# Transformer layer on one core: the order of the bias-band matmuls, of ScalarE's evictions and of VectorE's reciprocals is changed

## The chip, the cores and the metric

The kernel runs on one core of one Trainium2 chip. The metric is the device time of one execution in microseconds (us), as the median of several runs.

## The reference

One layer on x of shape (1, 2048, 128), all in float32: a mixture-of-experts block, attention with a learned bias by distance, and the same mixture-of-experts block again.

```python
x = x + 0.5 * ffn(layernorm(x), ...)
x = x + attention(layernorm(x), ...)
x = x + 0.5 * ffn(layernorm(x), ...)
```

The attention cuts the 2048 rows into blocks of T = 128 queries and keys by the distance d: a key counts only where 0 <= d < 128. There are 16 heads of 64 columns.

```python
R = (X @ Wr + br)                        # 10 numbers per head and row
extra = einsum('bhtn,ntp->bhtp', R, D)   # bias by distance, from b_nd
logits = Q @ K.T / sqrt(64) + mask + extra
A = softmax(logits) @ V
out = A @ Wproj + bproj
```

The block `ffn` chooses 2 of 8 experts for every row by a softmax of router logits; an expert is silu(x Wg + bg) * (x Wu + bu), times Wo.

## The kernel before

Five engines run five instruction streams of their own, written out by hand, each in its program's order; they meet only at semaphores (`wait_ge`, `then_inc`). What stands first in a stream and waits holds all that stands behind it on that engine. TensorE's order is in the block `tensor` (from L1390), ScalarE's in `scalar` (L716), VectorE's in `vector` (L962), GpSimd's in `gpsimd` (L547) and SyncE's, which issues the transfers, in `sync` (L393).

The first expert block runs first, then attention in four groups g = 0 to 3 of 512 rows, then the second expert block. Parts of the expert blocks' routing, gathering, normalising and scattering are threaded through the attention groups. A group has two stages.

**The projection stage** (`qkv(g)`, L1577 on TensorE, L836 on ScalarE, L1203 on VectorE). `qk(g, i)` is a product of three matmuls with 512 columns for one pair of heads: i = 0 to 7 gives K, i = 8 to 15 gives Q, in PSUM bank i % 4; ScalarE takes out those with i % 4 in 0, 1 and VectorE those with i % 4 in 2, 3 (`qk_out`). `r_mm(g, q)` gives R for four heads, taken out by both (`r_out`). `project(g-1, 3)` (L1671) is the output projection of the last 128 rows of the group before: 8 matmuls that are written as 16 instructions, into the bank `misc`; VectorE adds it to x (`z_add`, L1169).

**The bias bands.** `e_mm(g, q)` (L1543) is one matmul of 512 columns that gives the bias of four heads for a block of 128 queries, into `misc`. ScalarE copies it to one of two buffers `es` (`e_out`, L807); in group 0 the first four are VectorE's, which adds a mask (`e_masked`, L1195). SyncE stores `es` to device memory in two transfers (`store_e`, L476 and L477), with rows that are one element longer than the buffer's, and loads it back as `wide` (`load_band`, L485), so that the bias stands shifted by one column a row. There are 16 bands in a group, four ahead of attention and then one in each step, for the step after the fourth next. The bank `misc` has one user at a time: `claim` (L1399) waits until the user before, by the list `USES` (L131 to L143), is out of it. And `e_out(g, q)` waits until the band before the last is stored (`skew_stored`, L809), since it writes over that buffer; the store of the band q - 2 is meant.

**The attention stage** (`attention(g)`, L1679, L863, L1245 and L611). Its 18 steps s = 0 to 17 are a software pipeline; a step has 4 (query block, head) tiles, in two pairs p = 2s and 2s + 1.

1. TensorE: `scores(g, s)` (L1620), 16 small matmuls.
2. VectorE: four operations (L1267) add the bias from `wide` and take the row's minimum; the `memset` of L1263 stands ahead of the four.
3. ScalarE: four exponentials (L891), each with its row's sum.
4. VectorE: `recip` (L1241, instruction L1243), one per pair.
5. GpSimd: one multiplication per pair (L635), in the order of the pairs.
6. TensorE: two steps later (LAG = 2) three transposes per pair (`pt`, L1634); VectorE copies them out (`pt_out`, L1235, instruction L1239).
7. TensorE: the product with V in two halves, `av(g, u, 0)` in step u + 2 and `av(g, u, 1)` in step u + 3; ScalarE takes it out (`av_out`, L858, instruction L860) in step u + 3. `av(g, u, 0)` waits for the copies of both pairs and for `av_out` of the tile group before.

TensorE's order within a step s is: the transposes of step s - 2, the band s + 4, `av(s-3, 1)`, `scores(s)`, `av(s-2, 0)`, and then in some steps one other thing: `project` (in steps `z_steps`: 6, 12 and 15; in group 3 they are 6, 11 and 15), the transposes of a normalised block, router logits. In a step after such a one, and in steps 0 and 1, the band comes later: `late(g, s)` (L127) is true, TensorE's `e_mm` stands behind `scores(s)`, and ScalarE's `e_out` behind the first exponential. In groups 1 and 2 the steps 7, 9 and 11 are late, in groups 0 and 3 the step 7.

VectorE has in some steps other work between its four operations and the next step's copies: `combine` (L1156) in steps 2, 4, 6 and 8 of groups 0 to 2, statistics for a normalisation (`stats`) in step `stats_step(g)` (3, in group 3: 8) and in step 9, and routing (`route_b`). ScalarE has `normalise` (L722), two blocks in each of two steps: steps 5 and 6 in groups 1 and 2 (10 and 11 in group 3), and 11 and 12 in groups 0 to 2. GpSimd has gathers and scatters between its multiplications, and the reciprocal root of a normalisation.

Of the kernel before, what the change touches and what calls it, by code (L numbers as in the profile page):

```python
# [132 lines left out]
for _g in range(NGROUP):  # L133
    for _s in range(NQ + LAG):
        if _s + 4 < NQ:
            USES.append(("e", _g, _s + 4))
        USES += step_uses(_g, _s)
    if _g + 1 < NGROUP:
        USES += [("e", _g + 1, 0), ("e", _g + 1, 1)]
    USES.append(("z", _g, 3))  # L140
    if _g + 1 < NGROUP:
        USES += [("e", _g + 1, 2), ("e", _g + 1, 3)]
# [43 lines left out]
def macaron(nc, x_in, wq, bq, wk, wv, wproj, bproj, wr, br, brev, wrt, wg, bg, wu, bu, wo, bo, out):  # L186
    with ExitStack() as ctx:
# [528 lines left out]
        def _(act):  # L716
# [119 lines left out]
            def qkv(g):  # L836
# [5 lines left out]
                r_out(g, 0)  # L842
                r_out(g, 1)
                r_out(g, 2)
                if g:
                    e_out(g, 0)
                r_out(g, 3)
                if g:
                    e_out(g, 1)
                qk_out(g, 8)  # L850
                qk_out(g, 9)
                if g:
                    e_out(g, 2)
                    e_out(g, 3)
# [8 lines left out]
            def attention(g):  # L863
                for s in range(NQ + LAG):
# [4 lines left out]
                    if s < NQ:  # L869
                        if s == 0:  # L870
                            nc.scalar.activation(warm[:, :], epst[:, 0:1], ACT.Exp)
                            e_out(g, 4)
                            v_out(g, 0)
                        if s > LAG:
                            av_out(g, s - LAG - 1)
                        if s + 4 < NQ and not late(g, s):
                            e_out(g, s + 4)
                        if s - T_STEP in (2, 3) and g + 1 < NGROUP:
                            half = s - T_STEP - 2
                            normalise(f"t{g + 1}", range(2 * half, 2 * half + 2))  # L880
                        if s - stats_step(g) in (2, 3) and g >= 1:
                            half = s - stats_step(g) - 2
                            normalise(f"x{3 + g}", range(2 * half, 2 * half + 2))
                        for i in range(4):
# [9 lines left out]
                            if (s == 1 and i == 1) or (s >= 2 and s + 4 < NQ and late(g, s) and i == 0):  # L894
                                e_out(g, s + 4)
                    if s == logits_step(g) + 1 and g >= 1:
# [65 lines left out]
        def _(dve):  # L962
# [240 lines left out]
            def qkv(g):  # L1203
# [8 lines left out]
                if g == 0:  # L1212
                    e_masked(0)
# [4 lines left out]
                else:  # L1218
                    e_masked(1)
                    e_masked(2)  # L1220
                qk_out(g, 10)
                qk_out(g, 11)
                if g == 0:
                    e_masked(3)
# [20 lines left out]
            def attention(g):  # L1245
                for s in range(NQ + LAG):
                    for k in range(2):
                        if s >= LAG:
                            pt_out(g, 2 * (s - LAG) + k)
# [564 lines left out]
```

## Time and profile before

| what | us |
|---|---|
| median of 3 runs | 589.95 |
| lowest and highest | 587.07, 596.17 |
| the profiled execution, device time | 589.95 |
| its span, first to last instruction | 588.2 |
| attention groups with their projections | about 140 to 466 of the span |
| TensorE's granted clock, mean | 0.954 of full |

The profile is of one execution on the core. The span leaves out some 1.7 us around the instructions. All starts below are in us from the span's start, and "L" with a number is a line of the kernel.

### The profile page before, as it was taken

How to read it: one execution, taken by the hardware profiler on the slowest of the kernel's cores; microseconds unless marked ns; L12 is line 12 of the kernel's file. 1: busy time of each engine (PE TensorE's matmuls, PEld its weight loads, DVE VectorE, ACT ScalarE, POOL GpSimd, SP SyncE). 2: the span in 40 equal slices, each digit the busy share in tenths (PEclk: the TensorE clock that was granted, in tenths of full speed). 3: DMA queues.
4: the chain of work that ended last, by engine and by line, in shares of the span. 5: the costliest groups of instructions: out<-in, count | busy, mean ns of one | idle time of the engine just before them, and what ended most of it. 6: DMA issues, size and time to landing. Idle time of an engine off the chain costs nothing.

```text
span 588.2 us, 16238 instructions
## 1 busy us (share of the span) xinstructions
PE 503.1 (86%) x5369; PEld 399.4 (68%) x5369; DVE 408.6 (69%) x1599; ACT 354.1 (60%) x1060; POOL 274.1 (47%) x350
## 2 busy tenths in 40 slices
PE   3769479998999999999799998899989689999960
PEld 3447368887667777667677676677767578788850
DVE  5778536874778764788945878875776857866862
ACT  5435347664587755688645888446877438566630
POOL 7465606511066650477520776411877432126725
PEclk9969869998999999999999999999999979999995
DMA  8563356313587703787306777116875113234432
GB/s 268 192 187 101 111 142 188 99 52 108 139 215 188 207 12 78 184 208 190 90 11 154 186 193 187 32 30 173 220 199 164 47 32 95 71 104 129 127 104 71
DMA packets 113617, 77.76 MB, mean 132 GB/s; under 512 B 9664, under 2 KB 110048, under 8 KB 113536
## 3 DMA queue, kind: packets, MB, share of 16 engines
q1 hardware_dynamic: 109440, 68.32, 43.0%
q0 software_dynamic: 4096, 8.40, 5.3%
q8 instruction: 46, 0.75, 0.5%
q14 instruction: 35, 0.29, 0.2%
HBM read 42.58 MB, written 34.11 MB: 130 GB/s over the span
## 4 chain that ended last, share of the span: by engine, by line
PE 49%; DVE 20%; issue 12%; POOL 8%; ACT 7%; DMA 3%; SPq 0%; POOLq 0%; DVEq 0%; ACTq 0%
PE bank L1676 6%; PE av_banks L1667 4%; POOL xs L570 4%; ACT work L891 4%; PE bank L1639 3%; DVE work L1267 3%; PE bank L1395 3%; DVE work L1239 3%; PE bank L1502 3%; PE bank L1397 3%; PE bank L1396 3%; PE bank L1490 3%; PE bank L1487 3%; PE bank L1488 2%; PE av_banks L1525 2%
## 5 line engine op out<-in xcount | busy, mean ns | idle before, releaser
L635 POOL TENSOR_TENSOR work<-work,rsum 128x384 f32<-128x384 f32 x128 | 103.6, 826 | 152.4 <-DVE rsum L1243 151.5
L891 ACT ACTIVATE work<-work,nmx 128x192 f32<-128x192 f32 x256 | 113.4, 445 | 27.7 <-DVE nmx L1267 23.5
L1239 DVE COPY work<-bank 128x384 f32<-128x384 f32 x128 | 69.1, 546 | 31.2 <-PE bank L1639 30.3
L595 POOL DMA_INDIRECT wide<-ys,idx x64 | 62.0, 969 | 55.9 <-PE bank L1490 21.6
L1667 PEld LDWEIGHTS av_banks<-work,vt 64*64 64x64 f32 x2048 | 55.7, 132 | 45.5 <-DVE work L1239 23.9
L1267 DVE CUSTOM_DVE_ANT_0 work<-bank,wide 128x192 f32<-128x192 f32 x256 | 76.0, 352 | 14.5 <-issue 13.3
L1667 PE MATMUL av_banks<-work,vt 64*64 64x128 f32 (+1 forms) x2048 | 71.9, 255 | 14.1 <-DVE work L1239 10.3
L1639 PE MATMUL bank<-ident,work 128*128 128x128 f32 x384 | 59.4, 282 | 6.5 <-POOL work L635 4.7
L777 ACT ACTIVATE work<-bank 128x256 f32<-128x256 f32 x99 | 37.9, 383 | 30.6 <-PE bank L1490 26.4
L1630 PE MATMUL bank<-kt,qt 64*64 64x192 f32 x1024 | 53.9, 325 | 0.9 <-DVE qt L1186 0.9
L570 POOL DMA_INDIRECT xs<-xn,idx x32 | 31.7, 992 | 48.5 <-PE bank L1490 30.1
L1639 PEld LDWEIGHTS bank<-ident,work 128*128 128x128 f32 x384 | 41.7, 141 | 16.5 <-POOL work L635 9.2
L1127 DVE TENSOR_TENSOR work<-bank,work 128x256 f32<-128x256 f32 x99 | 41.2, 417 | 16.7 <-ACT work L777 15.0
L891 ACT ACTIVATION_READ_ACCUMULATOR work<-work,nmx 128x1 f32 x256 | 48.3, 188 | 0.0
L1487 PE MATMUL bank<-w_all,xth 128*128 x99 | 45.8, 462 | 2.2 <-ACT xth L771 2.0
L570 POOL DMA_INDIRECT xs<-wide,idx x32 | 32.2, 1006 | 28.6 <-issue 19.1
L811 ACT ACTIVATE es<-bank 128x512 f32<-128x512 f32 x60 | 35.3, 588 | 15.4 <-PE bank L1546 14.4
L791 ACT ACTIVATE work<-av_banks 128x256 f32<-128x256 f32 (+1 forms) x52 | 19.5, 374 | 39.3 <-PE av_banks L1525 39.3
L1490 PE MATMUL bank<-w_all,xtl 128*128 x99 | 41.0, 414 | 1.9 <-DVE xtl L1119 1.7
L860 ACT ACTIVATE qt<-av_banks 128x256 f32<-128x256 f32 x64 | 24.0, 375 | 29.2 <-PE av_banks L1667 29.2
L1488 PE MATMUL bank<-w_all,xth 128*128 x99 | 40.0, 404 | 0.0
L1132 DVE TENSOR_TENSOR rs<-bank,rs 128x512 fp32r<-128x512 f32 (+1 forms) x52 | 34.3, 660 | 5.8 <-ACT rs L784 4.1
(244 smaller groups left out, 1229.2 us busy)
## 6 DMA issues: line engine op xcount, KB each, us to landing
wide<-skew SPq DMA_DIRECT2D x64, 384.0 KB, 4.6
skew<-es SPq DMA_DIRECT2D x128, 128.0 KB
es<-xs SPq DMA_DIRECT2D x47, 128.0 KB, 2.5
ys<-work SPq DMA_DIRECT2D x47, 128.0 KB
xs<-work SPq DMA_DIRECT2D x1, 1984.0 KB, 7.6
xs<-work SPq DMA_DIRECT2D x2, 960.0 KB, 6.2
skew<-kt SPq DMA_DIRECT2D x4, 384.0 KB, 3.3
x<-in_L_attn_X SPq DMA_DIRECT2D x4, 256.0 KB, 3.8
```

The source lines that it names most:

```text
L570: nc.gpsimd.indirect_dma_start(out=xs[buf], out_offset=bass.IndirectOffsetOnAxis(ap=idx[:, k, b:b + 1], axis=0), in_=src, in_offset=None). ...
L595: nc.gpsimd.indirect_dma_start(out=dst, out_offset=None, in_=ys[SEGS[r][2]], in_offset=bass.IndirectOffsetOnAxis(ap=idx[:, k, b:b + 1], ax ...
L635: nc.gpsimd.tensor_tensor(pn_s[p % 4].rearrange("p (h c) -> p h c", h=2), ex_s[p % 4].rearrange("p (h c) -> p h c", h=2), ri, ALU.mult).th ...
L891: nc.scalar.activation(ex_s[n // 2 % 4][:, WIN * (i % 2):WIN * (i % 2) + WIN], lg_s[n % 8], ACT.Exp, bias=nmx[:, n:n + 1], scale=-1.0, acc ...
L1239: v.tensor_copy(pt_s[p % 4], ptb[p % 2][:, 0:2 * WIN]).then_inc(pt_done, 1)
L1267: v.tensor_tensor_reduce(out=lg_s[n % 8], in0=bank[(2 * s + i % 2) % SCORE_BANKS][:, 256 * (i // 2):256 * (i // 2) + WIN], in1=wide[:, s % ...
L1487: mm(o, hi, weights(n, 0, 512), start=True, stop=False)
L1488: mm(o, hi, weights(n, 512, 512), start=False, stop=False)
L1490: mm(o, lo, weights(n, 0, 512), start=False, stop=True).then_inc(gu_full, 1)
L1630: ins = mm(bank[(2 * s + half) % SCORE_BANKS][o:o + HALF, 256 * jj:256 * jj + WIN], qt[r, j, c:c + HALF], kt[r, j, c:c + WIN], start=True, ...
L1639: ins = nc.tensor.transpose(ptb[p % 2][:, P * k:P * k + P], pn_s[p % 4][:, P * k:P * k + P], ident[:, :])
L1667: ins = mm(dst, vt[r, block, P * j + 64 * hh:P * j + 64 * hh + 64], moving, start=(both and run == 0), stop=(not both and run == 1))
```

## The change

Nothing is computed in another way, and no instruction is added or taken away. Five things move:

1. Projections, TensorE: the four bands leave their places behind `r_mm(2)`, `qk(7)`, `qk(9)` and `qk(11)`. `project(g-1, 3)` comes first, and then `e_mm(0), qk(8), e_mm(1), qk(9), e_mm(2), qk(10), e_mm(3), qk(11)`. `USES` follows.
2. Projections, ScalarE: `e_out(q)` and `qk_out(8 + q)` stand in the same order; for group 0, VectorE's `e_masked(q)` likewise.
3. Attention, ScalarE: in steps that are not late `e_out(g, s+4)` stands ahead of `av_out`, not behind it.
4. Attention, ScalarE: `normalise` stands behind the step's exponentials, not ahead of them.
5. Attention, VectorE: the reciprocal of a step's first pair leaves the next step (it stood behind that step's first copy) and stands in the same step, right behind the four operations; the reciprocal of the second pair stands where the first's was.

```diff
--- before.py
+++ after.py
@@ -135,11 +135,9 @@
         if _s + 4 < NQ:
             USES.append(("e", _g, _s + 4))
         USES += step_uses(_g, _s)
-    if _g + 1 < NGROUP:
-        USES += [("e", _g + 1, 0), ("e", _g + 1, 1)]
     USES.append(("z", _g, 3))
     if _g + 1 < NGROUP:
-        USES += [("e", _g + 1, 2), ("e", _g + 1, 3)]
+        USES += [("e", _g + 1, q) for q in range(4)]
 USES += [("x", 7), ("r", 7), ("p", 4)]
 
 
@@ -839,19 +837,13 @@
                     act.wait_ge(bq_scaled, 1)
                     for i in (0, 1, 4, 5):
                         qk_out(g, i)
-                r_out(g, 0)
-                r_out(g, 1)
-                r_out(g, 2)
-                if g:
-                    e_out(g, 0)
-                r_out(g, 3)
-                if g:
-                    e_out(g, 1)
-                qk_out(g, 8)
-                qk_out(g, 9)
-                if g:
-                    e_out(g, 2)
-                    e_out(g, 3)
+                for q in range(4):
+                    r_out(g, q)
+                for q in range(4):
+                    if g:
+                        e_out(g, q)
+                    if q < 2:
+                        qk_out(g, 8 + q)
                 qk_out(g, 12)
                 qk_out(g, 13)
 
@@ -871,16 +863,10 @@
                             nc.scalar.activation(warm[:, :], epst[:, 0:1], ACT.Exp)
                             e_out(g, 4)
                             v_out(g, 0)
+                        if s + 4 < NQ and not late(g, s):
+                            e_out(g, s + 4)
                         if s > LAG:
                             av_out(g, s - LAG - 1)
-                        if s + 4 < NQ and not late(g, s):
-                            e_out(g, s + 4)
-                        if s - T_STEP in (2, 3) and g + 1 < NGROUP:
-                            half = s - T_STEP - 2
-                            normalise(f"t{g + 1}", range(2 * half, 2 * half + 2))
-                        if s - stats_step(g) in (2, 3) and g >= 1:
-                            half = s - stats_step(g) - 2
-                            normalise(f"x{3 + g}", range(2 * half, 2 * half + 2))
                         for i in range(4):
                             if (s, i) in ((0, 2), (1, 1), (1, 3)):
                                 v_out(g, 3 if s == 0 else 4 if i == 1 else 7)
@@ -893,6 +879,12 @@
                                                  accum_out=sums[:, n:n + 1]).then_inc(p_ready, 1)
                             if (s == 1 and i == 1) or (s >= 2 and s + 4 < NQ and late(g, s) and i == 0):
                                 e_out(g, s + 4)
+                    if s - T_STEP in (2, 3) and g + 1 < NGROUP:
+                        half = s - T_STEP - 2
+                        normalise(f"t{g + 1}", range(2 * half, 2 * half + 2))
+                    if s - stats_step(g) in (2, 3) and g >= 1:
+                        half = s - stats_step(g) - 2
+                        normalise(f"x{3 + g}", range(2 * half, 2 * half + 2))
                     if s == logits_step(g) + 1 and g >= 1:
                         route_exp(1 + g)
                     if s >= NQ:
@@ -1209,19 +1201,15 @@
                 qk_out(g, 3)
                 qk_out(g, 6)
                 r_out(g, 2)
-                if g == 0:
-                    e_masked(0)
                 r_out(g, 3)
                 qk_out(g, 7)
                 if g:
                     z_add(g - 1, 3)
-                else:
-                    e_masked(1)
-                    e_masked(2)
-                qk_out(g, 10)
-                qk_out(g, 11)
-                if g == 0:
-                    e_masked(3)
+                for q in range(4):
+                    if g == 0:
+                        e_masked(q)
+                    if q >= 2:
+                        qk_out(g, 8 + q)
                 qk_out(g, 14)
                 qk_out(g, 15)
 
@@ -1244,11 +1232,12 @@
 
             def attention(g):
                 for s in range(NQ + LAG):
-                    for k in range(2):
-                        if s >= LAG:
-                            pt_out(g, 2 * (s - LAG) + k)
-                        if 1 <= s <= NQ:
-                            recip(g, 2 * (s - 1) + k)
+                    if s >= LAG:
+                        pt_out(g, 2 * (s - LAG))
+                    if 1 <= s <= NQ:
+                        recip(g, 2 * s - 1)
+                    if s >= LAG:
+                        pt_out(g, 2 * (s - LAG) + 1)
                     if s == X_STEP + 1 and g + 1 < NGROUP:
                         x_lo(g + 1)
                     if s - 1 in z_steps(g):
@@ -1271,6 +1260,7 @@
                                                    accum_out=nmx[:, n:n + 1]).then_inc(l_ready, 1)
                         if s < 2:
                             v_out(g, (1, 5)[s])
+                        recip(g, 2 * s)
                         if s < 2:
                             v_out(g, (2, 6)[s])
                         if s in COMBINE_STEPS and g + 1 < NGROUP:
@@ -1570,10 +1560,6 @@
                     pe.wait_ge(hl_ready, RUN1[1])
                 three(ptb[q % 2][:, :], r_hi[:, q, :], r_lo[:, q, :], xh[:, :], xl[:, :]).then_inc(rs_full, 1)
 
-            def band(g, q):
-                pe.wait_ge(rs_lo, g * 4 + q + 1)
-                e_mm(g, q)
-
             def qkv(g):
                 if g == 0:
                     pe.wait_ge(misc_done, USE["t", 0] + 1)
@@ -1587,18 +1573,14 @@
                 qk(g, 3)
                 qk(g, 6)
                 r_mm(g, 2)
-                band(g, 0)
                 r_mm(g, 3)
                 qk(g, 7)
-                band(g, 1)
                 if g:
                     project(g - 1, 3)
-                qk(g, 8)
-                qk(g, 9)
-                band(g, 2)
-                qk(g, 10)
-                qk(g, 11)
-                band(g, 3)
+                for q in range(4):
+                    pe.wait_ge(rs_lo, g * 4 + q + 1)
+                    e_mm(g, q)
+                    qk(g, 8 + q)
                 for i in range(12, NQK):
                     qk(g, i)
```

## Rows read from the trace of the kernel before

**Rows 1.** The page, part 1: busy us, share of the span, instructions per engine.
```profile
PE 503.1 (86%) x5369; PEld 399.4 (68%) x5369; DVE 408.6 (69%) x1599; ACT 354.1 (60%) x1060; POOL 274.1 (47%) x350
```
**Rows 2.** Table by windows: start:end, length, busy per engine, PEclk, DMA share, GB/s.
```profile
158.00:215.00 57.00, 53.34 (x880) 40.23 (x876) 43.28 (x229) 43.81 (x162) 34.87 (x43) 1.00 0.66 171
215.00:238.00 23.00, 22.02 (x171) 16.77 (x170) 10.52 (x19) 11.12 (x20) 3.63 (x4) 1.00 0.34 79
...
440.00:443.00 3.00, 1.40 (x23) 1.03 (x23) 1.67 (x11) 2.79 (x11) 2.80 (x4) 1.00 0.77 219
```
**Rows 3.** The waits: engine and line waited for, us in total, times, longest.
```profile
POOL work L635 <- DVE rsum L1243: 151.5, 52, 22.5
```
**Rows 4.** Timeline, projections of group 1: start, length, engine, line, [idle, releaser].
```profile
227.03 0.39 PE L1546 MATMUL bank<-b_mix,rs 128*128 128x512 f32 x1
...
227.51 0.60 ACT L811 ACTIVATE es<-bank 128x512 f32<-128x512 f32 x1
...
228.16 2.05 PE L1676 MATMUL bank<-wp_s,qt 128*128 128x128 f32 x16 [0.75 <-ACT es L811]
...
230.32 0.29 DVE L1173 TENSOR_TENSOR x<-bank,x 128x128 f32<-128x128 f32 x1 [1.45 <-PE bank L1676]
...
233.06 0.39 PE L1546 MATMUL bank<-b_mix,rs 128*128 128x512 f32 x1
...
237.18 0.88 PE L1630 MATMUL bank<-kt,qt 64*64 64x192 f32 x16 [0.24 <-DVE qt L1186]
```
**Rows 5.** Timeline of VectorE, projections of group 0.
```profile
148.70 0.69 DVE L1199 TENSOR_TENSOR es<-bank,work 128x512 f32<-128x512 f32 x1
...
152.83 0.69 DVE L1199 TENSOR_TENSOR es<-bank,work 128x512 f32<-128x512 f32 x1 [1.21 <-DMA skew<-es]
```
**Rows 6.** Timeline of SyncE's queue, projections of group 0.
```profile
150.13 0.62 SPq L477 DMA_DIRECT2D skew<-es  x1
```
**Rows 7.** The page, part 6: KB each, median us from issue to landing.
```profile
wide<-skew SPq DMA_DIRECT2D x64, 384.0 KB, 4.6
```
**Rows 8.** One line: the memset that opens each of the 64 attention steps.
```profile
L1263 DVE MEMSET gate<- x64: 59/59/59, 159.0 to 460.0; 128x1 f32 x64
```
**Rows 9.** Timeline of group 1, attention steps 3 to 5.
```profile
250.30 0.35 DVE L1267 CUSTOM_DVE_ANT_0 work<-bank,wide 128x192 f32<-128x192 f32 x1
...
251.21 0.44 ACT L891 ACTIVATE work<-work,nmx 128x192 f32<-128x192 f32 x1
...
251.42 0.28 DVE L980 BATCH_NORM_STATS2 st<-x 128x6 f32<-128x128 f32 x1
...
251.56 0.19 ACT L891 ACTIVATION_READ_ACCUMULATOR work<-work,nmx 128x1 f32 x1
...
253.06 0.15 DVE L1243 RECIPROCAL rsum<-sums 128x2 f32<-128x2 f32 x1
...
253.36 1.61 POOL L635 TENSOR_TENSOR work<-work,rsum 128x384 f32<-128x384 f32 x2 [0.63 <-DVE rsum L1243]
...
255.03 0.55 PE L1639 MATMUL bank<-ident,work 128*128 128x128 f32 x3 [0.24 <-POOL work L635]
...
257.04 0.35 DVE L1267 CUSTOM_DVE_ANT_0 work<-bank,wide 128x192 f32<-128x192 f32 x1 [0.46 <-issue]
```
**Rows 10.** Timeline of group 1, the turn to step 6, and the start of step 7.
```profile
259.21 0.45 ACT L891 ACTIVATE work<-work,nmx 128x192 f32<-128x192 f32 x1
...
259.70 0.38 ACT L860 ACTIVATE qt<-av_banks 128x256 f32<-128x256 f32 x1
...
259.99 0.59 ACT L811 ACTIVATE es<-bank 128x512 f32<-128x512 f32 x1
...
260.23 0.56 PE L1667 MATMUL av_banks<-work,vt 64*64 64x128 f32 x16
...
260.46 0.87 ACT L739 ACTIVATE xn<-x,nmr,rstd 128x127 f32<-128x127 f32 x2
...
264.66 0.35 DVE L1267 CUSTOM_DVE_ANT_0 work<-bank,wide 128x192 f32<-128x192 f32 x1
```

## The prediction

> **What bounds the kernel now.** I read the page first. No engine is full: TensorE is busy for 86% of the span, VectorE for 69%, GpSimd for 47% [rows 1]. A share over the whole span mixes stages, so the table by windows comes next. It shows three kinds of stage: the expert blocks, which the change does not touch; the attention groups, where TensorE is busy 53.3 of 57 us, VectorE 43.3, ScalarE 43.8 and GpSimd 34.9; and the projections, where TensorE alone is full, 22.0 of 23 us [rows 2]. In the projections every pause of TensorE is therefore time. In attention four engines pass a step round, and what ends last changes from step to step. The waits name GpSimd, which sits 151.5 us on reciprocals of VectorE [rows 3]; that looks like the wait to remove, but it is idle time of the engine with the least work, and it costs only where GpSimd's second product ends last. So I went through the timeline, step by step, over the 64 steps that the memset opens [rows 8], and put beside each step's start the end of the scores, of VectorE's previous work and of GpSimd's second product. In 17 steps the second pair of transposes starts within 0.1 us after GpSimd's product (as at 255.03, after 253.36 + 1.61 = 254.97 [rows 9]). In 18 steps VectorE has no pause from one start to the next: steps 2, 4, 8, 9 in group 0; 2, 3, 8, 9, 11, 13 in groups 1 and 2; 8 and 14 in group 3. The others hang on TensorE, above all those with an output projection.
>
> **The projections.** TensorE's work stays the same; its pauses change. Before, in group 1, band 1 is issued at 227.03 and leaves the array's input 0.23 later; `project` waits until 228.16 for ScalarE's copy of that band (227.51 + 0.60): a pause of 0.9 us, which goes [rows 4]. What comes in its place, with the projection some 0.7 + 0.2 + 0.4 us earlier, at 226.8, and its 16 instructions out at 228.85: band 0 must wait until VectorE has added the projection. That took 0.1 + 0.29 us after the last matmul [rows 4], so 0.45 with the signal. Band 0 goes at 229.3, and ScalarE has it out at 230.45 (matmul and signal 0.55, copy 0.6). TensorE has `qk(8)` (three matmuls, 0.70) in between and waits 0.25 for band 1. `qk_out(8)` (0.69) now stands between the two copies on ScalarE, so band 1 is out at 231.75, and band 2 waits 0.4. Then comes the large one. Band 3 needs `misc` free of band 2, and ScalarE's copy of band 2 writes over the buffer of band 0, whose store must have landed. Before, 3 us of other work stood between; now nothing does. In group 0 this wait is there to be read: VectorE had the first band out at 149.39, the second transfer of its store was issued at 150.13, and the third band's copy started at 152.83, waiting for it [rows 5, 6]: 2.7 us after the issue, 3.45 after the copy. Applied to group 1: 230.45 + 3.45 = 233.9, copied by 234.5, band 3 at 234.55, while `qk(10)` was issued by 232.7. TensorE stands 1.8 us. Added 0.45 + 0.25 + 0.4 + 1.8 = 2.9, removed 0.9: +2.0 in each of groups 1 to 3. As a check from the other end: band 3 was issued at 233.06 with 5 products up to the scores at 237.18 [rows 4]; now it is issued at 234.55 with 6, again +2.1. Queued behind ScalarE's waiting copy are `e_out(3)` and `qk_out(12)`; the latter is needed by 236.2 and comes at 236.0 or so. For group 0 the copies are VectorE's: its `e_masked(0)` now stands behind `r_out(3)` and `qk_out(7)` and ends at 150.85, so that band 1 waits 1.5, band 2 0.3, band 3 1.9, against 1.7 of pauses that go: +2.0. Four groups: **+8.0**. Lower bound: the copy of band 2 waits no longer than the shortest that the timeline allows, and everything else stays, 1.2 each or +5; upper bound: the store lands as late as a band's load, 4.6 us after its issue instead of 2.7 [rows 7], +3.9 each or +16, of which I take +11 for the range, since the stores have no load ahead of them in the queue at that point. The shifted band itself must be back for step 0: stored at 233.9, loaded by 238.6 with the 4.6 of [rows 7], needed at about 240.3. It just holds.
>
> The store's price can be set against a rule. The 2.7 us is a row. The Trainium skill (SBUF — State Buffer, The DMA setup-cost knee) puts a transfer at about 2 us fixed, mostly completion, plus its bytes over 436 GB/s, an estimate of 2.3 us for the 128 KB here; by that figure the four stalls together would be 1.6 us shorter. The trace's 2.7 us is used.
>
> **Attention, VectorE.** The reciprocal of the first pair now needs two exponentials of the same step. Step 3 of group 1 starts at 250.30; VectorE is through the four operations at 251.42; the second exponential, 251.21, has its sum at 251.56 + 0.19 = 251.75 [rows 9]. The reciprocal can start at 251.80: VectorE stands 0.36 us (1.50 less 1.12 and signal), and behind it stand `combine`, the statistics and the next copies. In late steps a band's copy (0.48) lies between the first two exponentials: 0.85. Where VectorE has no pause this is paid in full: 14 steps x 0.36 + 4 late ones (9 and 11 in groups 1 and 2) x 0.87 = 8.5, and 0.2 each in three steps with a pause of 0.16 = 0.6. **+9.1**. In steps 0 and 1 other waits of VectorE, for the fourth exponential, cover it.
>
> **Attention, GpSimd.** The gain: the first product leaves the chain. Before, from the first reciprocal (253.06) both products followed in 1.61, until 254.97, and the next but one start came 2.07 later at 257.04 [rows 9]. Now that place in VectorE's order holds the second reciprocal and one product of 0.83 follows: 0.78 less. But the wait of 0.36 and the first reciprocal (0.07 of issue) now stand ahead in the same step: 0.35 is left per two steps. It only gives back what VectorE lost: 1.3 in group 0, 0.6 in each of groups 1 and 2. **-2.5**. In group 3 GpSimd has a scatter and two products in each step and is itself full, so nothing comes back.
>
> **Attention, ScalarE.** Before, at the turn to step 6: last exponential 259.21, `av_out` 259.70 to 260.08, `e_out` 259.99, `av(…, 0)` on TensorE at 260.23 [rows 10]. ScalarE, not the band, was what both waited for, so with `e_out` first (259.99 to 260.46 is 0.47 of issue) `av_out` and with it the product move by 0.47. From one start over ScalarE to that product is then 3.12, from there to the next start 2.87 (0.51 + 0.33 + 2.03): 5.99 for two steps. That lies under VectorE's new pace in groups 1 and 2, but over the 5.6 of steps 2 to 6 of group 3: +0.8, and +0.4 at step 6 of group 0. `normalise` behind the exponentials costs more: in step 5 of groups 1 and 2 its 0.87 us [rows 10] now stand ahead of `av_out` of step 6, and so ahead of the product and the projection behind it. The exponentials start 0.4 earlier, so the product moves by 0.8 + 0.47 - 0.4 = 0.87, with the lateness of step 5 by 1.3, and from it to the start at 264.66 nothing pauses (4.43) [rows 10]; net of what is counted, 1.2 per group: +2.4. **+3.6**. Steps 8 of groups 1 and 2 were held by TensorE within 0.15 us: **-0.3**.
>
> Sum for attention: 9.1 - 2.5 + 3.6 - 0.3 = +9.9; bounds +2 (the waits hide behind TensorE in most steps) and +15. Total 8.0 + 9.9 = **+17.9**. The profiled execution is the median one, 589.95 with a span of 588.2: 607.9.
>
> **Rivals.** (A) GpSimd was the bound and the early reciprocal wins. For it: 151.5 us of waiting [rows 3] and 17 steps that hang on it. If each gave up the whole first product, 0.8, that is -13.6; with the projections' +8.0: 584.3. It decides from where VectorE's own pause (up to 0.9 us in these steps) is larger than the new wait plus what follows; against it, steps with `combine` alternate with them and have no pause. Chance 0.06. (B) The same direction, half the size: the projections cost only 1.4 each because ScalarE's copy of band 2 finds the store landed early, and TensorE's slack hides most of VectorE's waits, +2 to +4: 598. Chance 0.20. (C) The new pauses lower TensorE's clock. The granted clock stood at 1.00, that is 2.4 GHz, even in a stretch with 1.40 of 3 us busy [rows 2], and a pause of 1.8 us is like that one. If the products after the pause ran at 1.2 GHz, some 3 us in each group, +12: 620. Chance 0.04. The Trainium skill (TensorE: Matmul & The Clock Gate, Why this matters for your kernels) warns that pauses between bursts drop the clock; the trace speaks against it here. The forecast keeps 0.70.
>
> **How the numbers follow.** A measurement of this kernel tells about 2% from no change, which is 578.2 to 601.8. The forecast case spans 601 to 614. The range takes in most of B: 597 to 614. Slower by over 2%: most of the forecast case, and C: 0.73. Within: B, the forecast's edge and most of A: 0.24. Faster: 0.03.
>
> **What would show it.** Right: in the projections a pause of TensorE of about 1.8 us ahead of the last band, with ScalarE (group 0: VectorE) waiting for the store; a new wait of the reciprocal on ScalarE, 0.3 to 0.4 us in most steps; L860 later against the step's start, and a longer step 6 in groups 1 and 2; GpSimd's total wait smaller, to no use. Wrong: projections of unchanged length, two-step sums under 6.2 us throughout, or a granted clock under 1.00 between 140 and 466.

## The result, and the profile after

The changed kernel takes 619.65 us (median; 617.05 to 621.32) where the kernel before, run beside it, takes 590.07: a ratio of 1.0515 [1.0453, 1.0579], slower. The forecast was 607.9 with a range of 597 to 614. The direction was right; the time lies outside the range, 29.6 us above before where 17.9 were worked out. The profiled execution after took 615.45 us with a span of 613.3, against 588.2 before.

Two stages hold the difference. Each time below runs between two instructions that both kernels have: "attention" from VectorE's first operation of step 0 to that of step 15, "projections" from the second matmul of a group's third `r_mm` to that first operation of step 0.

| us | group 0 | 1 | 2 | 3 | sum after - before | predicted |
|---|---|---|---|---|---|---|
| attention before | 52.10 | 55.60 | 56.77 | 54.78 | | |
| attention after | 55.32 | 60.51 | 62.08 | 55.94 | +14.6 | +9.9 |
| projections before | 12.50 | 13.18 | 13.17 | 13.18 | | |
| projections after | 16.11 | 15.57 | 17.31 | 16.34 | +13.3 | +8.0 |

Their sum, 27.9, agrees with the medians' 29.6. The span grew by 25.1 only, because the first expert block, which the change does not touch, happened to end some 4 us earlier in this execution (it moves by as much from one profile of this study to the next), and the second one took 1.2 longer. One profile is one execution: the sum for attention came out 1.8 and 3.6 us above before in two kernels below that leave attention as it was (e1 and e6), so a difference of that size between two such sums is not the edit's alone.

The page's first part answers to [rows 1]: as many instructions, hardly more busy time except VectorE's 8 us, and the rest is idle.

```profile
PE 507.2 (83%) x5369; PEld 402.8 (66%) x5369; DVE 416.6 (68%) x1599; ACT 354.0 (58%) x1060; POOL 275.7 (45%) x350
```

The waits answer to [rows 3] (engine and line that waits, what it waits for: us in total, times, longest). The third line is the predicted new wait of the reciprocal on ScalarE; before it was 8.0 us. GpSimd's wait was to shrink from 151.5. It grew, by 17.6, and 14.5 of these lie in the four longest waits, one ahead of each group, while the projections run: 17.1, 21.7, 21.7 and 22.5 us before, 19.9, 24.9, 26.6 and 26.1 after.

```profile
POOL work L633 <- DVE rsum L1231: 169.1, 68, 26.6
...
DVE rsum L1231 <- ACT work L877: 31.2, 85, 0.9
...
ACT es L809 <- DMA skew<-es: 8.9, 6, 2.2
```

**Projections.** The timeline of group 0 (start, length, engine, line, and in brackets the idle time before and what ended it) answers to [rows 5] and, for TensorE, to [rows 4]:

```profile
148.75 0.40 PE L1387 MATMUL bank<-xl,qkv_hi 128*128 128x512 f32 x1
150.27 0.69 DVE L1191 TENSOR_TENSOR es<-bank,work 128x512 f32<-128x512 f32 x1 [2.43 <-DMA skew<-es]
151.10 0.77 PE L1536 MATMUL bank<-b_mix,rs 128*128 128x512 f32 x1 [1.96 <-DVE es L1191]
151.67 0.63 PE L1385 MATMUL av_banks<-xh,qkv_hi 128*128 128x512 f32 x1
152.09 0.63 PE L1386 MATMUL av_banks<-xh,qkv_lo 128*128 128x512 f32 x1
...
154.40 0.40 PE L1386 MATMUL bank<-xh,qkv_lo 128*128 128x512 f32 x1
154.63 0.39 PE L1387 MATMUL bank<-xl,qkv_hi 128*128 128x512 f32 x1
```

The pause before band 3 is there as predicted, 1.96 us for 1.9, with VectorE held by the store. (In groups 1 to 3 it is 1.60, 1.79 and 2.37, with ScalarE held.) But the products behind it are not those of before. They take 0.63 us and start 0.42 apart, where the last two take 0.4 and start 0.23 apart. The table by windows (start:end, length, busy us of each engine, then TensorE's granted clock, DMA share, GB/s) gives the reason, in groups 0, 1 and 2:

```profile
147.00:150.00 3.00, 1.97 (x8) 0.99 (x6) 0.69 (x1) 0.69 (x1) 0.00 (x0) 1.00 0.66 138
150.00:153.00 3.00, 1.90 (x5) 1.54 (x6) 2.04 (x3) 0.00 (x0) 0.00 (x0) 0.61 0.67 157
153.00:156.00 3.00, 3.00 (x12) 2.44 (x11) 0.98 (x2) 1.60 (x3) 0.00 (x0) 0.82 0.98 247
...
235.00:238.00 3.00, 1.40 (x7) 0.86 (x6) 0.75 (x1) 0.60 (x1) 0.00 (x0) 1.00 0.72 141
238.00:241.00 3.00, 3.00 (x15) 2.41 (x14) 1.31 (x2) 1.84 (x4) 0.00 (x0) 1.00 0.91 251
325.00:328.00 3.00, 1.21 (x6) 0.71 (x5) 0.75 (x1) 0.65 (x2) 0.00 (x0) 1.00 0.69 131
328.00:331.00 3.00, 3.00 (x9) 2.39 (x8) 0.75 (x1) 1.24 (x2) 0.00 (x0) 0.53 0.94 253
```

Behind the pauses of groups 0 and 2 (1.96 and 1.79 us) the clock stands at 0.61 and 0.53 over the window, that is for most of it at 1.2 GHz; behind those of groups 1 and 3 it stays at 2.4, though the latter is the longest. The clock fell once more within these stretches, in attention: step 10 of group 2 ran at 0.67, with TensorE busy 5.02 of its 5.15 us (before: 4.77 us at 1.00). A clock under 1.00 in the groups was one of the prediction's own signs of being wrong. Seven or eight products at 0.425 us instead of 0.23 are about 1.5 us in each of the two groups.

**Attention.** The timeline of group 1, steps 2 and 3, answers to [rows 9]:

```profile
252.86 0.35 DVE L1256 CUSTOM_DVE_ANT_0 work<-bank,wide 128x192 f32<-128x192 f32 x1
...
253.13 0.19 ACT L877 ACTIVATION_READ_ACCUMULATOR work<-work,nmx 128x1 f32 x1
...
253.78 0.17 DVE L1231 RECIPROCAL rsum<-sums 128x2 f32<-128x2 f32 x1 [0.28 <-ACT work L877]
253.87 0.33 DVE L1157 SCALAR_TENSOR_TENSOR x<-wide,wab,x 128x128 f32<-128x128 f32 x1
254.09 0.83 POOL L633 TENSOR_TENSOR work<-work,rsum 128x384 f32<-128x384 f32 x1 [0.80 <-DVE rsum L1231]
254.23 0.83 DVE L1159 SCALAR_TENSOR_TENSOR x<-wide,wab,x 128x128 f32<-128x128 f32 x1
...
255.99 0.35 DVE L1256 CUSTOM_DVE_ANT_0 work<-bank,wide 128x192 f32<-128x192 f32 x1
```

The reciprocal starts 1.47 us after the step (252.31 to 253.78); 1.50 was predicted. What was not: the second operation of `combine`, L1159, takes 0.83 us. It starts while GpSimd's product runs (254.09 to 254.92) and ends 0.14 after it. The groups of instructions by line (total busy, mean ns) show the same over the run, first after, then before, where the line is L1167:

```profile
L1159 DVE SCALAR_TENSOR_TENSOR x<-wide,wab,x 128x128 f32<-128x128 f32 x32 | 17.1, 534 | 1.1
```
```profile
L1167 DVE SCALAR_TENSOR_TENSOR x<-wide,wab,x 128x128 f32<-128x128 f32 x32 | 12.3, 384 | 1.1
```

In 10 of the 12 attention steps with a `combine` it takes 0.83 or 0.84 us, never before the change. Step 2 of group 1 went from 2.84 to 3.68: 0.36 for the reciprocal's wait and 0.48 for this. The Trainium skill (SBUF — State Buffer, Who interferes with whom) states it: a VectorE instruction with two SBUF inputs contends with a GpSimd instruction that reads SBUF, and the second one waits until the first is finished. The trace agrees, with 0.35 to 0.83 us.

**The turn to step 6** answers to [rows 10]:

```profile
265.18 0.86 ACT L737 ACTIVATE xn<-x,nmr,rstd 128x127 f32<-128x127 f32 x2
265.95 0.57 ACT L809 ACTIVATE es<-bank 128x512 f32<-128x512 f32 x1
266.43 0.36 ACT L852 ACTIVATE qt<-av_banks 128x256 f32<-128x256 f32 x1
266.94 0.56 PE L1649 MATMUL av_banks<-work,vt 64*64 64x128 f32 x16 [1.11 <-ACT qt L852]
...
271.36 0.35 DVE L1256 CUSTOM_DVE_ANT_0 work<-bank,wide 128x192 f32<-128x192 f32 x1 [0.17 <-issue]
```

`normalise` and `e_out` stand ahead of `av_out`, TensorE waits 1.11 us for it, and the next step starts 4.42 after that product, where 4.43 was predicted. Step 6 took 5.45 us, before 4.29: +1.16 for a predicted 1.2.

### The profile page after: what moved, and what is told of

Read it like the earlier page. It is cut to its first block, busy times and chain, and to the rows that moved or that the text cites. A ratio compares the mean times of both kernels' runs of the same rounds, so it can differ in the third digit from the quotient of the medians.

```text
span 613.3 us, 16238 instructions
## 1 busy us (share of the span) xinstructions
PE 507.2 (83%) x5369; PEld 402.8 (66%) x5369; DVE 416.6 (68%) x1599; ACT 354.0 (58%) x1060; POOL 275.7 (45%) x350
## 4 chain that ended last, share of the span: by engine, by line
PE 43%; DVE 25%; issue 12%; ACT 9%; POOL 5%; DMA 4%; SPq 1%; DVEq 0%; POOLq 0%; ACTq 0%
ACT work L877 6%; DVE work L1227 5%; PE bank L1658 5%; DVE work L1256 4%; POOL xs L568 4%; PE av_banks L1649 3%; PE bank L1385 3%; PE bank L1492 3%; PE bank L1477 2%; PE bank L1480 2%; PE bank L1478 2%; PE bank L1621 2%; PE bank L1386 2%; PE bank L1387 2%; PE av_banks L1515 2%
## 5 line engine op out<-in xcount | busy, mean ns | idle before, releaser
L633 POOL TENSOR_TENSOR work<-work,rsum 128x384 f32<-128x384 f32 x128 | 105.5, 828 | 178.0 <-DVE rsum L1231 169.1
L1621 PE MATMUL bank<-ident,work 128*128 128x128 f32 x384 | 56.9, 283 | 2.2 <-DVE vt L1221 1.0
L1621 PEld LDWEIGHTS bank<-ident,work 128*128 128x128 f32 x384 | 43.1, 143 | 7.9 <-DVE vt L1221 2.8
L1231 DVE RECIPROCAL rsum<-sums 128x2 f32<-128x2 f32 x128 | 20.8, 162 | 31.4 <-ACT work L877 31.2
L1536 PE MATMUL bank<-b_mix,rs 128*128 128x512 f32 x64 | 31.2, 487 | 11.9 <-ACT es L809 5.8
```

Of the source, the lines that this page charges most:

```text
L633: nc.gpsimd.tensor_tensor(pn_s[p % 4].rearrange("p (h c) -> p h c", h=2), ex_s[p % 4].rearrange("p (h c) -> p h c", h=2), ri, ALU.mult).th ...
L1621: ins = nc.tensor.transpose(ptb[p % 2][:, P * k:P * k + P], pn_s[p % 4][:, P * k:P * k + P], ident[:, :])
```

## The experiments

Twelve kernels. Each is the kernel before with the edit shown, unless it says otherwise; a ratio is against the kernel before on the same chip.

**Each part alone.** e1_bands has parts 1 and 2 of the change, e2_recip part 5, e3_eout part 3, e4_norm part 4.

```diff
 e1, TensorE (ScalarE, VectorE and USES likewise)
-                band(g, 0)
                 r_mm(g, 3)
                 qk(g, 7)
-                band(g, 1)
                 if g:
                     project(g - 1, 3)
+                for q in range(4):
+                    band(g, q)
+                    qk(g, 8 + q)
 e2, VectorE
+                    if 1 <= s <= NQ:
+                        recip(g, 2 * s - 1)
...
+                        recip(g, 2 * s)
 e3, ScalarE
+                        if s + 4 < NQ and not late(g, s):
+                            e_out(g, s + 4)
                         if s > LAG:
                             av_out(g, s - LAG - 1)
-                        if s + 4 < NQ and not late(g, s):
-                            e_out(g, s + 4)
 e4, ScalarE: the two `normalise` of a step behind `for i in range(4)`
```

> Only the projection stage is changed: the four bands, the projection ahead of them, and the evictions of this stage. Theory (the pause for the store of band 0, and a lower clock of TensorE behind it in some groups): the stretch from the start of r_mm(2) to the scores of step 0 grows by 2.0 to 2.5 us in a group whose clock stays at 1.00 and by 3.5 to 4 us where it falls, +10 to +14 us in all, 600 to 604 us; the attention steps 0 to 15 keep 52.1, 55.6, 56.8 and 54.8 us in groups 0 to 3. Rival (only the pause that I had forecast): +8 us, 598 us, granted clock 1.00 throughout. Rival (the late bands hold the attention steps too): steps longer than before by some us.

> Only VectorE's reciprocals are moved. Theory (wait on ScalarE of 0.36 us, and the second operation of combine held until GpSimd's product ends, 0.48 us more): steps 2, 4 and 8 of groups 0 to 2 take 3.68 us instead of 2.84 to 2.98, the second operation of combine 0.83 us instead of 0.35, and attention grows by 10 to 12 us in all: 600 to 602 us. Rival (the wait alone, as I had forecast): such steps take 3.20 us and attention grows by 6 to 7 us, 596 to 597 us. Rival (the early reciprocal frees the chain over GpSimd): no longer than before, 590 us or less.

> Only ScalarE's copy of the band stands ahead of av_out in the steps that are not late. Theory (av_out and the product behind it 0.47 us later, which is over the pace of the other engines only in group 3): steps 2 to 6 of group 3 take 0.5 to 1 us more together, step 6 of group 0 up to 0.4, +1 to +2 us in all, 591 to 592 us. Rival (it delays the product in every step): +0.3 us or more in each of some 30 steps, +9 us, 599 us. Rival (there is always room on ScalarE): 590 us.

> Only normalise stands behind the step's exponentials. Theory (av_out of the next step and the projection behind it are later): step 6 of groups 1 and 2 takes 0.3 to 0.6 us more, less than with the other change to ScalarE's order together (there 5.45 instead of 4.29), +0.5 to +1.5 us in all. Rival (the exponentials come 0.4 us earlier and that is what counts): steps 5, 11 and 12 of groups 0 to 2 are shorter and the time is 1 to 2 us less than before.

| kernel | median us | ratio | attention, sum - before | projections - before |
|---|---|---|---|---|
| e1 | 605.15 | 1.0233 [1.0154, 1.0312] | +1.8 | +13.1 |
| e2 | 605.12 | 1.0233 [1.0154, 1.0312] | +14.9 | 0 |
| e3 | 592.12 | 1.0042 [1.0002, 1.0082] | +3.8 | -0.1 |
| e4 | 592.25 | 1.0068 [1.0028, 1.0108] | +2.4 | +0.4 |

The -0.1 and +0.4 are group 0's alone, where the stretch moves by as much without an edit. Projections and attention are two separate losses, of equal size. e1 gives +1.9, +2.4, +4.5 and +4.3 us in the four groups, and here it is groups 2 and 3 in which the clock falls, so it is no property of a group. Its +1.8 in attention, which it does not touch, is mostly step 14 of group 2 at a clock of 0.75 (+0.90) and step 6 of group 3 at full clock (+0.87). The windows of group 3 of e1:

```profile
412.00:415.00 3.00, 1.60 (x5) 1.34 (x6) 0.31 (x2) 1.01 (x2) 0.00 (x0) 0.84 0.62 144
415.00:418.00 3.00, 3.00 (x9) 2.33 (x9) 0.69 (x1) 1.37 (x3) 0.00 (x0) 0.59 1.00 265
```

e2 shows the reciprocal's move alone: steps 2, 4 and 8 of group 0 at 3.69 us (before 2.84), `combine`'s second operation at 0.83 in the same 10 of 12. In steps 11, 12 and 13 of group 2 it shows the clock again (windows as above, one for each step):

```profile
368.50:373.30 4.80, 2.50 (x55) 1.89 (x54) 3.97 (x18) 3.69 (x14) 2.04 (x3) 1.00 0.44 92
373.30:379.50 6.20, 6.07 (x75) 5.43 (x79) 3.69 (x18) 2.25 (x9) 2.41 (x4) 0.72 0.39 118
379.50:384.13 4.63, 3.28 (x74) 2.64 (x72) 4.17 (x20) 2.61 (x10) 2.81 (x3) 1.00 0.01 2
```

Step 11, late, has grown by VectorE's wait: in group 1 from 3.87 to 4.79 us, in group 2 from 3.44 to 4.80 (there step 10 ahead of it went from 4.77 to 3.91). TensorE is busy only 2.50 of it, and stands for 2.43 us in one piece (timeline):

```profile
373.43 0.56 PE L1669 MATMUL av_banks<-work,vt 64*64 64x128 f32 x16 [2.43 <-DVE work L1239]
```

In step 12, full of TensorE's work, its clock is at 0.72: 6.20 us for 4.49. Group 1 of the same execution has the same pause (2.42), and its step 12 keeps 1.00 and takes 4.56. Over all fourteen profiles, a pause of 2.42 to 2.56 us in step 11 of group 1 or 2 was followed by a low clock in step 12 in four of eight cases, one of 1.47 to 2.22 in none of twenty. So part of what a held-up VectorE costs is sometimes paid by the clock in the next step. Behind step 13 the clock is 0.58 in step 14, and group 2 is 2.3 us longer from step 15 to the next group, too; that need not be the edit, for step 14 of group 2 also ran at 0.75 in e1 and at 0.67 in e6, where attention is as before.

e3 costs 0.49 in step 3 of group 3 and 0.28 in its step 5, as derived, but also 0.41 to 0.48 in the steps 8 of groups 0 to 2, where VectorE was believed to hide it: +3.8, where the working had 1.2 for this edit. Some 0.8 of the 3.8 stand in steps 10 and 11 of groups 1 and 2 and need not be the edit: in group 1 the two together grew by 0.4 in e6, too. e4 costs 0.31 at step 6, not 1.16: without `e_out` ahead of `av_out` there is room left. It costs 0.37, 0.18 and 0.60 at step 12 of groups 0 to 2 as well, behind the two blocks that `normalise` has in step 11; the working had nothing there.

**e11_act_both** has both edits of ScalarE, e3 and e4.

> Both changes to ScalarE's order together, nothing else. Theory (normalise and the band's copy both stand ahead of av_out in step 6): step 6 of groups 1 and 2 takes 5.0 to 5.3 us, 0.3 to 0.6 more than the sum of the two alone (4.29 + 0.31 + 0.07 = 4.67); attention +5 to +7 us, 596 us. Rival (the two add up): 4.67 us there, +6 us or less, and the rest of the 5.45 us of the changed kernel comes from the moved reciprocals.

597.68 us, 1.0163 [1.0089, 1.0237]; attention +7.0, against 3.8 + 2.4. Step 6 of groups 1 and 2 takes 5.07, more than the 4.67 that the two alone would add up to: the two waits stand in one chain, `normalise`, `e_out`, `av_out`, product. Over the whole change the ratios of e1, e2 and e11 add up to 6.3%, and it measured 5.15. The intervals allow that difference to be nothing, but single steps show that the parts hide each other in places: step 8 of group 0 grew by 0.85 in e2, by 0.42 in e11 and by 0.85 in the changed kernel.

**The store.** e5_bands_two_more is e1 with bands 2 and 3 in two further buffers (the idle `work`), so that no copy waits for a store; steps 0 and 1 wait for the stores instead.

```diff
+        def e_buf(q):
+            return work[:, 768 * (q - 2):768 * (q - 2) + 512] if q in (2, 3) else es[:, q % 2, :]
...
-                if g or q >= 2:
+                if q >= 4 or (g and q < 2):
                     act.wait_ge(skew_stored[q % 2], 32 * (8 * g + q // 2))
...
+                        if s < 2:
+                            dve.wait_ge(skew_stored[s], 32 * (8 * g + 2))
```

> As e1_bands, and bands 2 and 3 of a group go to two buffers of their own (in work), so that no copy of this stage waits for a store. Theory (the store is what TensorE stands for ahead of band 3): the stretch from the third r_mm to the scores falls from 14.6 (16.5 to 16.7 where the clock fell) to 12.7 to 13.0 us, all products at 1.00, 591 to 594 us. Rival (the order of ScalarE's copies and evictions is the bound): 14 us or more stay.

596.25 us, 1.0076 [1.0042, 1.0110]. The timeline of TensorE in group 1, and of ScalarE:

```profile
231.45 0.47 PE L1538 MATMUL bank<-b_mix,rs 128*128 128x512 f32 x1
231.95 0.60 ACT L813 ACTIVATE work<-bank 128x512 f32<-128x512 f32 x1
...
232.69 0.47 PE L1538 MATMUL bank<-b_mix,rs 128*128 128x512 f32 x1
```

Band 3 follows band 2 after 1.24 us with `qk(10)` between; there is no pause, and the clock is 1.00 from 140 to 170 and from 225 to 240. Projections are +5.9 instead of e1's +13.1, and step 0 behind them takes 3.7 instead of 4.3, another 2.2 in four groups. The large pause, and what hangs on it, was the store's. The expectation was better still, 591 to 594 us: up to the scores the stretch takes 13.1 us in groups 1 to 3 (before: 12.2; expected 12.7 to 13.0), and then VectorE stands ahead of step 0 for the stores, 1.89 us in group 1, which is the wait that this edit put there.

**The clock.** e6_bands_filler is e1 with seven matmuls more before band 3, whose results nothing uses: the pause stays, but TensorE works in it.

```diff
                 for q in range(4):
+                    if q == 3:
+                        pe.wait_ge(rs_lo, g * 4 + 4)
+                        for _ in range(7):
+                            mm(ptb[0][:, :], rs[:, 0, 0:P], b_mix[:, :], start=True, stop=True)
                     band(g, q)
```

> As e1_bands, with 7 matmuls of 512 columns into a free bank ahead of band 3; their result is used by nothing. They fill 1.6 us of a pause of 1.8 to 2.9 us. Theory (the pause lowers TensorE's clock behind it): the pause ends as late as before, but no product of the stage takes 0.63 us any more, so that the stretch is 13.5 to 15.3 us in all groups, and the time is 2 to 4 us under e1_bands: 600 to 603 us. Rival (the clock falls for another reason): products of 0.63 us remain in two groups, 605 us. Rival (the clock is nothing, the matmuls add their time): 14.6 and more in all groups, 606 us or more.

599.98 us, 1.0145 [1.0103, 1.0187], a median 5 us under e1's for 28 instructions more (the intervals of the two ratios overlap, the single times do not). Timeline of group 1:

```profile
233.78 1.79 PE L1586 MATMUL bank<-b_mix,rs 128*128 128x512 f32 x7
235.60 0.47 PE L1534 MATMUL bank<-b_mix,rs 128*128 128x512 f32 x1
235.91 0.40 PE L1383 MATMUL av_banks<-xh,qkv_hi 128*128 128x512 f32 x1
```

The filling takes the time of the pause, band 3 goes when it would have gone, and no product behind it is slow in any of the four groups: projections +9.7 instead of +13.1. Nor is one slow in the projections of e5 and e12, where the pause is gone: with e6 that makes none of twelve, against four of eight in the changed kernel and e1. So the clock is a cost of its own, separate from the pause. In attention e6's clock fell in steps 14 of group 2 and 10 and 11 of group 3, which its filling does not reach: +3.6 there.

**The exclusion on SBUF.** e7_recip_hold is e2, but GpSimd's first product of a step with `combine` waits for the `combine`.

```diff
                     pool.wait_ge(rc_ready, g * NP + p + 1)
+                    if p % 2 == 0 and p // 2 in COMBINE_STEPS and g + 1 < NGROUP:
+                        pool.wait_ge(comb, 4 * g + 5 + COMBINE_STEPS.index(p // 2))
```

> As e2_recip, but in the steps with a combine GpSimd's first product waits until VectorE has done the combine. Theory (the product and the second operation of combine, which reads two operands from SBUF, exclude each other): that operation takes 0.35 us again, steps 2, 4 and 8 take 3.20 us instead of 3.69, 10 x 0.48 = 4.8 us less than e2_recip in attention: 600 us. Rival (VectorE is slow there for its own wait on the first operation of combine): 0.83 us and 3.69 us stay, 605 us.

600.87 us, 1.0191 [1.0134, 1.0248]. Against e2's 1.0233 the intervals overlap; the steps decide. Step 2 of group 1:

```profile
247.60 0.33 DVE L1167 SCALAR_TENSOR_TENSOR x<-wide,wab,x 128x128 f32<-128x128 f32 x1
247.97 0.35 DVE L1169 SCALAR_TENSOR_TENSOR x<-wide,wab,x 128x128 f32<-128x128 f32 x1
...
248.49 1.61 POOL L637 TENSOR_TENSOR work<-work,rsum 128x384 f32<-128x384 f32 x2 [1.45 <-DVE x L1169]
```

0.35 again, and the steps 2 and 8, and 4 in group 0, take 3.19 or 3.20 instead of 3.69. Seven steps pay it; in the steps 6 TensorE ends last and hides it (4.52 or 4.56 in e2 and e7 alike). 7 x 0.49 = 3.4, and attention as a whole is 3.9 shorter than e2's. What is left over before, 3.20 for 2.84, is the reciprocal's wait, 0.36.

**The place of the reciprocal.** e8_recip_behind moves the first pair's reciprocal into its own step too, but behind `combine`, statistics and routing; e9_recip_some does so only in steps that have a `combine` or statistics.

```diff
 e8, VectorE
                         if s == stats_step(g) and g >= 1:
                             dve.wait_ge(z_added, g)
                             stats(f"x{3 + g}")
+                        recip(g, 2 * s)
 e9: the same under `if early(g, s)`, else where it was before
```

> The reciprocal of the first pair in its own step, but behind combine and the statistics. Theory (both costs of the move go where VectorE has other work first, and the shorter chain over GpSimd shows): steps 2, 4 and 8 take 2.84 to 2.98 us as before, the steps behind them 2.96 instead of 3.37, steps 9, 11 and 14 without statistics still 0.4 to 0.9 more; sum -1 to +3 us, 588 to 593 us. Rival (the move itself is dear in every step): 600 us or more.

> As before, but in the steps with a combine or statistics the reciprocal of the first pair stands in its own step, behind that work; all other steps as before. Theory (VectorE need not wait there, the product meets no combine, and the chain over GpSimd is shorter): steps 2, 4, 8 stay within 0.1 us, the steps behind them take 2.96 instead of 3.37 in group 0, step 4 of groups 1 and 2 some 0.4 less, 1.5 to 3 us in all, 0.3 to 0.5 per cent under before. Rival (no such step is held by GpSimd once it is moved): no difference.

e8: 596.88 us, 1.0102 [1.0055, 1.0149]. Steps 2, 4 and 8 are down to 2.90 to 3.16, and the wait is indeed covered by the work put ahead of it, but the late step 11 still takes 4.78, and step 12 behind it 6.18 in group 1 and 6.13 in group 2, both at a clock of 0.72. These two are 3.4 of the 6.9 that attention grew, and the time missed the expected 588 to 593 as well as the rival's 600. e9: 588.25 us, 0.9971 [0.9938, 1.0003]. Steps 3, 5 and 10 of group 0 fall from 3.37 to 2.96, which is rival A's mechanism at last, but the time comes back elsewhere: 0.57 in step 11 of group 0 (3.61 for 3.04), 0.2 in steps 10 and 11 of group 1 together, and in this execution 1.32 in step 6 of group 2 (5.63 for 4.30), where ScalarE's copy of a band stood 1.33 us for a store. Over its runs e9 cannot be told from no change.

**Repairs.** e10_best is e9 with e5's buffers, in the order of before. e12_repaired is the changed kernel with e5's buffers and e7's wait.

> As e9_recip_some, with the order of the bands as before and the two more buffers of e5_bands_two_more. Theory: step 0 takes 3.7 us instead of 4.1 to 4.3 in each group, as it did there, and group 0's projections lose the wait of VectorE for a store; 4 to 6 us under before in all, 585 to 588 us, a ratio of 0.990 to 0.993. Rival (what step 0 gains is lost in step 1 or 2): as e9_recip_some.

> The changed kernel with its two largest causes taken out: two more buffers for bands 2 and 3, and GpSimd's product behind the combine. Theory: the stretch from the third r_mm to the scores is 13.1 us (12.0 in group 0) with the clock at 1.00, steps 2, 4 and 8 take 3.20 us; 9 to 11 us less in the projections, 5 us in attention, 2 in step 0: 600 to 604 us. Rival (one delay hides the other, so that taking both out brings less than their sum): 607 us or more.

e10: 588.87 us, 0.9998 [0.9966, 1.0030]; step 0 took 4.35 us (group 0: 3.90) and not 3.7, so the buffers shorten it only with the bands in e5's places; why was not looked into. e12: 608.38 us, 1.0320 [1.0258, 1.0381]. Projections +5.9 and steps 2 and 8 at 3.19 to 3.33 (step 4 of group 0: 3.44), much as in the single repairs, but attention is still +11.1 and the median only 11.3 us under the changed kernel, where 600 to 604 us were expected and the rival had 607 or more. Step 14 of group 2, 5.22 us for 3.26 at a clock of 0.58, is one more slow one; that one delay hid the other, as the rival has it, is not shown. No version beats the kernel before by more than the measurement can tell.

## Why the prediction was wrong in size

- **What bounds the kernel, and GpSimd's wait as idle time that costs nothing: right.** The early reciprocal did not pay. But its total was to fall and rose by 17.6 us, 14.5 of it while GpSimd waits through the longer projections: the total was no measure of what the early reciprocal gives back.
- **Projections, +8.0: mis-sized, +13.3.** The pause before band 3 is there in each group. Its price without slow products is (13.3 - 15 x 0.195) / 4 = 2.6 us a group against 2.0; e6, where no product is slow, gives 2.4. That is +2.4 of the 5.3 missing. The wait for the store was taken from group 0 alone, 2.7 us after its issue; in group 3 the store landed 3.59 us after it and the pause is 2.37. The four pauses before band 3, from one matmul's start to the next less the usual 0.23, are 8.4 us where 7.3 were forecast; the other 1.3 of the 2.4 was not followed up. The remaining 2.9 is the clock.
- **Rival C: its mechanism is real, its price and its chance were wrong.** "The trace speaks against it here" rested on one window [rows 2]. One window does not prove that the next one keeps its clock: of eight pauses in the profiles of the changed kernel and e1, four (1.79, 1.94, 1.96 and 2.17 us) ended with a clock near half, and four (1.60, 1.61, 1.62 and 2.37) did not. The Trainium skill's warning (TensorE: Matmul & The Clock Gate, Why this matters for your kernels), that pauses between bursts drop the clock, was set aside on that; the runs bear it out. The price was 12 us in the rival and 2.9 in the projections of the run.
- **VectorE's wait, +9.1: the wait was right, its neighbour was missed.** 0.28 us idle and 1.47 after the start, +0.87 in steps 9 and +0.92 in step 11 of group 1, as derived; step 11 of group 2 grew by 1.35. The working had `combine` standing behind the reciprocal with its old duration. But an earlier reciprocal also starts GpSimd earlier, right into `combine`: 7 x 0.49 = 3.4 us of the 4.7 missing in attention. This is the step that failed, the duration of what stands behind the moved reciprocal; beside it stands the clock that rival C had and the sum had not. The remaining 1.3 is what is left of several that the working had not. The wait was paid in step 14 of groups 0 and 1, too (+0.38 and +0.37, the same in e2), `normalise` cost step 12 of group 0 (+0.51; e4 alone +0.37), and step 10 of group 2, at its low clock, grew by 0.38. Against that, steps 13 of groups 1 and 2, where 0.36 each was to be paid, did not grow.
- **GpSimd, -2.5: right.** Steps 3 and 5 of group 0 are 0.41 shorter each, as are others like them; groups 1 and 2 give 0.5 each in steps 4 and 5. In group 3, where nothing was to come back, steps 9, 10 and 13 are shorter by 0.40, 0.31 and 0.65, and step 14 is longer by 0.87.
- **ScalarE, +3.6: step 6 held** (+1.16 for 1.2). Alone the two edits cost 7.0 (e11), since `av_out` and `normalise` are on the path in more steps than the working had (steps 8 and 12); within the whole change VectorE's waits cover part of that, and what is left there was not measured by itself.
- **The range** ended at 614. Of its own bounds, +16 and +15, the first was cut to 11 and the two were not added up; added in full they reach 589.95 + 31 = 621, which holds the result.

## What to carry to other kernels

When an engine is to start earlier, look up what runs on the neighbour at its new time and which operands that reads, before taking its duration from the old trace. Separate a buffer's reuse from its store by other work, or give it one more buffer: the pause is paid twice if the clock falls behind it. And the engine with the longest wait in the list may be just the one with the least to do.

## What was not expected of the hardware

- The same code in one execution, four times: behind pauses of 1.79 and 1.96 us TensorE's products took 0.63 us, behind 1.60 and 2.37 us they took 0.39. The length of the pause alone does not decide it, and what does was not found.
- The same in attention: two groups of one execution of e2 with a pause of 2.42 and 2.43 us in the same step, and a clock of 0.72 over the next step in one of them only.
- A VectorE `scalar_tensor_tensor` of 128x128 with its inputs in SBUF went from 0.35 to 0.83 us next to a GpSimd product, which itself kept its 0.83.
- Work that nobody needs can pay: with seven unused matmuls in each group e6's median is some 5 us under that of e1, though still above the kernel before.
